# One fused transformer layer on one core: the hand-written order of all five engines laid out anew

## The chip, the cores and the metric

The kernel runs on one core of one Trainium2 chip. The metric is the device time of one launch in microseconds, the median of three runs. Five engines take part: TensorE (PE in the profile; its weight loads are PEld), VectorE (DVE), ScalarE (ACT), GpSimd (POOL) and SyncE (SP), which issues every DMA. Each engine has its own stream of instructions and runs it strictly in the order written; they meet only at semaphores.

## The reference, cut to what matters

For 32 images of 3x336x336: a tokenizer (16x16 patches, so 441 tokens of width 256), then one layer of two parts.

```python
h = patches @ W.T + b                                        # tokenizer
z = layernorm(h)
adj = the 32 nearest neighbours of each token in z           # a mask, 441 x 441
q, k, v = split(z @ Wqkv)                                    # 8 heads of 64
h = h + softmax(where(adj, q @ k.T * SCALE, -inf)) @ v @ Wout + bout
z = layernorm(h)
w = softmax((z @ W_x + b_x) @ W_slice / temperature)         # 64 slices for each head
token = (w.T @ (z @ W_fx + b_fx)) / (sum(w) + 1e-5)
out_slice = softmax(token @ W_q @ (token @ W_k).T * SCALE) @ (token @ W_v)
h = h + (w @ out_slice) @ W_out + b_out
```

## The kernel before

**Tiles.** An image has four row tiles of tokens (three of 128, a folded one of 57). The scores of the 8 heads come in 14 steps of two 128x441 tiles each, `score_step(B, 0)` to `(B, 13)`. Most matmuls run on float16 pairs: every operand is split into a high part, written by ACT, and a low part (value minus high), written by DVE or POOL, and a product takes three matmuls.

**Turns.** `over_images` (in `build`) runs `opening()`, then `body(Turn(n))` for n = 1 to 30, then `closing()`, on each engine. A body works on five images at once, in different stages: G (tokenizer), F (neighbours, first scores), B (attention), A (projection, logits, slice weights) and Z (slice attention, output). The order of the calls in `body` is the schedule: nothing else sets it. The next body begins where the last one ends, so the work of step 0 to 2 of an image lies at the end of one body and steps 3 to 13 in the next.

**One score step.** PE `score_step(B, s)` (L678 to L688) fills two of four score banks; DVE `row_minima` (L1678) adds the mask, writes `sm` and the row minimum; ACT `exps` (L1197) takes the exponential and the sum; DVE `recips` (L1685) the reciprocal; ACT `high_probs` (L1208) writes the high half; POOL `low_probs` (L2262 twice, then L2268 twice) writes `en` and the low half; SP `turn_probs` transposes the result by DMA, and PE `pv` (L711) multiplies it by v. Two steps share the buffers: `row_minima` of step s waits until `high_probs` and `low_probs`' L2262 of step s-2 have read `sm` (for step 1 of the next image that is step 13 of this one), and `high_probs` of step s waits until the transposes of step s-2 have landed.

**Around the change.** At a turn's end, DVE turns the neighbour scores of image F into the mask (`masks`, L1774) and normalizes A's slice tokens (`tokens`, L1836 to L1848); PE `token_tr` (L845) transposes those. POOL `low_sw` (L2324) writes the low half of A's slice weights, which PE `tokens` (L646 on `fx_h,sw_hl`) reads; POOL `low_z` (L2312) that of G's normalized tokens. After the projection, DVE `proj_moments` (L1800) gives the moments, POOL `root2` the scale, ACT `high_z2` (L1240, L1243) and POOL `low_z2` the normalized tokens for `logits` (L646 on `wlog_h,z2T`), and DVE `logits` and `logit_sums` (L1811 to L1829) the softmax that POOL `slice_weights` (L2342) waits for. SP `load(G, t)` copies patch tile t into one of two buffers once PE `tok(G, t-2)` has read it; `turn_z2` transposes z2; `store(Z)` writes the output.

**PSUM.** Two pairs of banks, `front` and `rest`, are handed round in the order of the tables `front_slots` and `rest_slots`; a group of matmuls waits until the group two places before it has been read.

Of the kernel before, what the change touches and what calls it, by code (L numbers as in the profile page):

```python
# [157 lines left out]
def build(nc, xt, wtok, btok, wqkv, wout, bout, wfx, bfx, wxT, bx, wslice, bslice, temp,  # L158
# [8 lines left out]
    with ctx:  # L167
# [53 lines left out]
        x2 = sb("x2", [P, NP])  # L221
# [69 lines left out]
        def pair_of_sems(slots):  # L291
# [108 lines left out]
        def _(sp):  # L400
# [97 lines left out]
            def body(turn):  # L498
                Z, A, B, F, G = turn.roles()
                if Z is not None:  # L500
                    turn_sw(Z, 0)
                if A is not None:
                    turn_probs(A, 11)
                if Z is not None:
                    turn_sw(Z, 1)
                if F is not None:
                    turn_z(F)
                if A is not None:
                    turn_probs(A, 12)
                if Z is not None:  # L510
                    turn_sw(Z, 2)
                if A is not None:
                    turn_probs(A, 13)
                if B is not None:
                    turn_probs(B, 0)
                if Z is not None:
                    turn_sw(Z, 3)
# [3 lines left out]
                if G is not None:  # L521
                    load(G, 0)
                if B is not None:
                    turn_probs(B, 3)
                    turn_probs(B, 4)
                if Z is not None:
                    store(Z)
                if G is not None:
                    load(G, 1)
                if B is not None:  # L530
                    turn_probs(B, 5)
                    turn_probs(B, 6)
                if G is not None:
                    load(G, 2)
                if B is not None:
                    turn_probs(B, 7)
# [4 lines left out]
                if G is not None:  # L541
                    load(G, 3)
                if B is not None:
                    turn_probs(B, 9)
                    turn_probs(B, 10)

            def opening():
# [5 lines left out]
                turn_z(first)  # L553
                load(second, 1)
                load(second, 2)
# [4 lines left out]
                load(third, 0)  # L560
# [3 lines left out]
                turn_probs(first, 4)  # L564
                turn_probs(first, 5)
                turn_probs(first, 6)
                load(third, 2)
                turn_probs(first, 7)
                turn_probs(first, 8)
                load(third, 3)  # L570
                turn_probs(first, 9)
                turn_probs(first, 10)

            def closing():
                a, b, c = [Turn(n) for n in (BATCH - 1, BATCH, BATCH + 1)]
                before, pre, last = [Image(n) for n in (BATCH - 3, BATCH - 2, BATCH - 1)]
                turn_sw(before, 0)
# [4 lines left out]
                turn_sw(before, 2)  # L582
                turn_probs(last, 0)
                turn_sw(before, 3)
# [5 lines left out]
                turn_probs(last, 6)  # L590
                turn_probs(last, 7)
                turn_z2(pre)
                store(before)
                turn_probs(last, 8)
                turn_probs(last, 9)
                turn_probs(last, 10)
                turn_sw(pre, 0)
                turn_probs(last, 11)
                turn_sw(pre, 1)
                turn_probs(last, 12)  # L600
                turn_sw(pre, 2)
                turn_sw(pre, 3)
                turn_probs(last, 13)
# [13 lines left out]
        def _(pe):  # L617
# [293 lines left out]
            def body(turn):  # L911
# [10 lines left out]
                if B is not None:  # L922
                    score_step(B, 3)
                    score_step(B, 4)
                if Z is not None:
                    token_scores(turn, Z)
                if A is not None:
# [18 lines left out]
                if Z is not None:  # L946
                    outputs(turn, Z, 0)
                    outputs(turn, Z, 1)
                    outputs(turn, Z, 2)
                if B is not None:  # L950
                    vals(turn, B, 3)
                if Z is not None:
                    outputs(turn, Z, 3)
                if B is not None:
                    qk(turn, B, "k", 3)
                if A is not None:
                    proj(turn, A, 0)
                    proj(turn, A, 1)
                    proj(turn, A, 2)
                    proj(turn, A, 3)  # L960
                if B is not None:
                    score_step(B, 7)
                    score_step(B, 8)
                if F is not None:
                    qk(turn, F, "q", 0)
                if B is not None:
                    pv(turn, B, 0)
                if G is not None:
                    tok(turn, G, 0)
                if B is not None:  # L970
                    score_step(B, 9)
# [3 lines left out]
                if B is not None:  # L975
                    score_step(B, 10)
# [1568 lines left out]
```

## Time and profile before

| | us |
|---|---|
| Median of 3 runs (2720.45 to 2725.14) | 2721.16 |
| The profiled execution, its time | 2724.26 |
| The profiled execution, its span | 2722.5 |
| PE busy, share of the span | 2567.4, 94% |
| DVE busy | 2357.9, 87% |
| POOL busy | 2181.5, 80% |
| ACT busy | 1915.2, 70% |
| DMA queue, share of 16 engines | 75.5% |
| Mean granted TensorE clock | 0.979 |

Busy is the union of an engine's instructions. The durations of matmuls include a modelled end, so PE at 98% of a stretch can still hold short stops. In a timeline row, the start, the duration of the row's instructions together, the engine, the line and the tiles (output<-inputs) are followed by the idle time just ahead of it and what ended it, where there was any.

### The profile page before, as it was taken

Reading aid. Unit: us, or ns where it says so; the run is one execution under the profiler, and the core shown is the slowest. Engines: PE = TensorE matmul, PEld = TensorE weight load, DVE = VectorE, ACT = ScalarE, POOL = GpSimd, SP = SyncE. Lnnn points to the kernel's source line nnn. Section 1 sums busy time; section 2 is a strip of 40 time slices with the busy share of each in tenths; the row PEclk is TensorE's granted clock in tenths of the full one; section 3 lists DMA queues with packets and bytes.
Section 4 is the critical chain, followed back from the end, with each engine's and each line's share of the span. In section 5 each row is a group of like instructions: output and inputs, shape, how many; then the busy total and the mean of one; then the engine's idle time right before and its main releaser. Section 6 shows DMA issues by size and latency. Waiting matters only on the chain. (4 is left out here: it accounts for less than half of the span.)

```text
span 2722.5 us, 63813 instructions
## 1 busy us (share of the span) xinstructions
PE 2567.4 (94%) x19106; PEld 1558.3 (57%) x19106; DVE 2357.9 (87%) x6801; ACT 1915.2 (70%) x4325; POOL 2181.5 (80%) x2596
## 2 busy tenths in 40 slices
PE   5889999999999999999999999999999999999875
PEld 3445656665655666665566656566656556665443
DVE  5788999999899999899999989989998999998742
ACT  1677777777777777777777777777777777777742
POOL 1688888888888888888888888888888888888741
PEclk8999999999999999999999999999999999999986
DMA  4687877788787788887878878877887787886741
GB/s 133 119 144 135 145 140 143 136 154 145 137 141 144 139 147 150 139 147 135 145 140 150 150 136 145 140 142 138 153 146 136 140 144 141 147 149 122 118 83 35
DMA packets 1345817, 372.58 MB, mean 137 GB/s; under 512 B 1255201, under 2 KB 1344065, under 8 KB 1345473
## 3 DMA queue, kind: packets, MB, share of 16 engines
q1 hardware_dynamic: 1345472, 368.49, 75.5%
q8 instruction: 155, 2.54, 0.4%
q14 instruction: 190, 1.55, 0.2%
HBM read 56.07 MB, written 14.45 MB: 26 GB/s over the span
## 5 line engine op out<-in xcount | busy, mean ns | idle before, releaser
L2268 POOL TENSOR_TENSOR probs<-en,probs 128x441 f16<-128x441 f32 x896 | 915.3, 1045 | 125.7 <-ACT probs L1208 121.5
L1197 ACT ACTIVATE sm<-sm,nmx 128x441 f32<-128x441 f32 x896 | 584.1, 655 | 226.8 <-DVE nmx L1678 226.6
L2262 POOL TENSOR_SCALAR en<-sm,rec 128x441 f32<-128x441 f32 x896 | 586.4, 668 | 162.2 <-DVE rec L1685 162.1
L1678 DVE CUSTOM_DVE_ANT_0 sm<-scores,mask 128x441 f32<-128x441 f32 x896 | 515.0, 612 | 78.2 <-PE scores L678 29.9
L1208 ACT ACTIVATE probs<-sm,rec 128x441 f16<-128x441 f32 x896 | 544.9, 656 | 53.2 <-DVE rec L1685 27.7
L721 PE MATMUL front<-wtok_s,patches 128*128 128x256 f32 x1536 | 370.3, 392 | 16.5 <-DMA patches<-xt 16.5
L721 PEld LDWEIGHTS front<-wtok_s,patches 128*128 128x128 f32 x1536 | 285.7, 192 | 90.8 <-issue 46.4
L1768 DVE MATCH_REPLACE8 score<-top,score 128x441 f32<-128x441 f32 x512 | 304.7, 603 | 0.0
L1766 DVE MAX8 top<-score 128x8 f32<-128x441 f32 x512 | 288.5, 605 | 1.2
L711 PE MATMUL rest<-probsT,v_h 128*64 128x441 f16 x2048 | 240.4, 355 | 13.1 <-DVE fx_l L1596 10.9
L646 PE MATMUL front<-zT,wqkv_h 128*128 128x441 f16 x512 | 181.3, 354 | 8.0 <-DVE q_l L1596 4.8
L648 PE MATMUL front<-zT,wqkv_l 128*128 128x441 f16 x512 | 180.0, 351 | 0.0
L647 PE MATMUL front<-zT,wqkv_h 128*128 128x441 f16 x512 | 179.9, 351 | 0.0
L2342 POOL TENSOR_TENSOR sw<-sw,lrec 128x512 f32<-128x512 f32 (+1 forms) x128 | 117.2, 937 | 69.9 <-DVE lrec L1829 69.9
L1197 ACT ACTIVATION_READ_ACCUMULATOR sm<-sm,nmx 128x1 f32 x896 | 169.4, 189 | 0.0
L711 PEld LDWEIGHTS rest<-probsT,v_h 128*64 128x64 f16 x2048 | 112.2, 110 | 98.9 <-issue 45.8
L678 PE MATMUL scores<-k_h,q_h 64*128 64x441 f16 x384 | 136.7, 356 | 5.9 <-DVE nmx L1678 4.3
L646 PE MATMUL rest<-wout_h,oT_h 128*128 128x256 f16 x512 | 139.6, 273 | 0.1
L647 PE MATMUL rest<-wout_l,oT_h 128*128 128x256 f16 x512 | 139.5, 273 | 0.0
L648 PE MATMUL rest<-wout_h,oT_l 128*128 128x256 f16 x512 | 139.5, 273 | 0.0
L679 PE MATMUL scores<-k_h,q_h 64*128 64x441 f16 x384 | 136.8, 356 | 0.0
L1249 ACT ACTIVATE sw_hl<-sw 128x512 f16<-128x512 f32 (+1 forms) x128 | 72.8, 569 | 87.5 <-POOL sw L2342 87.4
(238 smaller groups left out, 7155.1 us busy)
## 6 DMA issues: line engine op xcount, KB each, us to landing
patches<-xt SPq DMA_DIRECT2D x96, 384.0 KB, 4.2
probsT<-probs SPq DMA_TRANSPOSE x1024, 3.3
patches<-xt SPq DMA_DIRECT2D x64, 192.0 KB, 3.3
out<-res SPq DMA_DIRECT2D x32, 384.0 KB
swT<-sw_hl SPq DMA_TRANSPOSE x128, 3.2
out<-res SPq DMA_DIRECT2D x32, 57.0 KB
probsT<-wqkv SPq DMA_DIRECT2D x1, 1024.0 KB, 5.8
probsT<-wout SPq DMA_DIRECT2D x2, 512.0 KB, 8.5
```

What stands on the lines that cost most here:

```text
L646: mm(out_, lhs[0], rhs[0], start=first, stop=False)
L647: mm(out_, lhs[0], rhs[1], start=False, stop=False)
L648: return mm(out_, lhs[1], rhs[0], start=False, stop=last)
L711: last = mm(bank_[own, 0:TOKENS], v_[:, m, p * P + j * DH:p * P + (j + 1) * DH], probsT[:, 2 * (p % 2) + j, x * NT + m, 0:TOKENS], start=f ...
L721: last = mm(bank_[:, 0:E], patches[t % 2][:, k, :], wtok_s[:, k, :], start=(k == 0), stop=(k == KT - 1))
L1197: A_(sm[n][:, 0:TOKENS], sm[n][:, 0:TOKENS], ACT.Exp, scale=-1.0, bias=nmx[:, n:n + 1], accum_out=den[:, n:n + 1]).then_inc(exp_done, 1)
L1208: A_(probs[n][:, 0, 0:TOKENS], sm[n][:, 0:TOKENS], ACT.Copy, scale=rec[:, n:n + 1]).then_inc(high_done, 1)
L1678: V.tensor_tensor_reduce(out=sm[n][:, 0:TOKENS], in0=score_banks[n][:, 0:TOKENS], in1=mask[B.turn()][:, t, 0:TOKENS], scale=-SCALE, scalar ...
L1766: V.max(out=top8[:, i, :], in_=score[:, i, 0:TOKENS]).then_inc(knn_step, 1)
L1768: V.match_replace(out=score[:, i, 0:TOKENS], in_to_replace=top8[:, i, :], in_values=score[:, i, 0:TOKENS], imm_value=TAKEN).then_inc(knn_s ...
L2262: G_.tensor_scalar(en[j][:, 0:TOKENS], sm[n][:, 0:TOKENS], rec[:, n:n + 1], 1.0, ALU.mult, ALU.mult)\
L2268: G_.tensor_tensor(probs[n][:, 1, 0:TOKENS], en[j][:, 0:TOKENS], probs[n][:, 0, 0:TOKENS], ALU.subtract)\
```

## The change

No instruction is added or removed in the whole program, and none changes its shape. The order of the calls in `opening`, `body` and `closing` is another on each of the five engines. Some calls also cross from the end of one body to the start of the next (SP's `turn_probs` of step 10, ACT's `high_sw` and `fxs` of tile 2, POOL's `bias_h2`), and `front_slots` swaps its last two entries, as PE now issues `qk(F, "q", 2)` ahead of `norms(G)`. The core of the diff, from the bodies:

```diff
@@ front_slots
-                       ("G", "tok", 3), ("F", "k", 1), ("F", "q", 1), ("G", "x2", 0), ("F", "q", 2)]
+                       ("G", "tok", 3), ("F", "k", 1), ("F", "q", 1), ("F", "q", 2), ("G", "x2", 0)]
@@ SP, body
+                if A is not None:
+                    turn_probs(A, 10)
+                    turn_probs(A, 11)
+                if G is not None:
+                    load(G, 0)
+                    load(G, 1)
...
+                if G is not None:
+                    load(G, 2)
+                    load(G, 3)
                 if Z is not None:
                     store(Z)
...
                     turn_probs(B, 9)
-                    turn_probs(B, 10)
@@ PE, body, end
+                if F is not None:
+                    score_step(F, 0)
+                    qk(turn, F, "q", 2)
+                if A is not None:
+                    tokens(turn, A, 0)
+                if F is not None:
+                    score_step(F, 1)
                 if G is not None:
                     norms(turn, G)
...
```

PE also issues step 9 ahead of `qk(F, "q", 0)` and `tok(G, 0)`, step 12 ahead of `logits(A, 0)`, and step 13 ahead of `fxs(A, 2)` instead of behind it. On POOL `bias_h2` moves from between `low_probs` 9 and 10 to between 2 and 3 of the next body.

**DVE where a turn ends.** Steady turn; each L1678 pair is one tile of `row_minima`, here of step 1 of image F; `mask` is `masks(F, 1)`, `snorm` and `token` are `tokens(A)`. Before:

```order
L1596 TENSOR_TENSOR oT_l<-rest,oT_h 128x441
L1774 SCALAR_TENSOR_TENSOR mask<-score,off_s 128x441 x2
L1678 ISA sm,nmx<-scores,mask 128x441
L1678 ISA nmx 128x1
L1678 ISA sm,nmx<-scores,mask 128x441
L1678 ISA nmx 128x1
L1685 RECIPROCAL rec<-den 128x2
L1596 TENSOR_TENSOR q_l<-front,q_h 128x441
L1836 TENSOR_SCALAR snorm<-rest 128x2 x2
L1841 RECIPROCAL snorm<-snorm 128x2 x2
L1848 TENSOR_TENSOR token<-rest,snorm 64x2x64 x4
```

Now:

```order
L1594 TENSOR_TENSOR oT_l<-rest,oT_h 128x441
L1594 TENSOR_TENSOR q_l<-front,q_h 128x441
L1676 ISA sm,nmx<-scores,mask 128x441
L1676 ISA nmx 128x1
L1676 ISA sm,nmx<-scores,mask 128x441
L1676 ISA nmx 128x1
L1772 SCALAR_TENSOR_TENSOR mask<-score,off_s 128x441 x2
L1683 RECIPROCAL rec<-den 128x2
L1834 TENSOR_SCALAR snorm<-rest 128x2 x2
L1839 RECIPROCAL snorm<-snorm 128x2 x2
L1846 TENSOR_TENSOR token<-rest,snorm 64x2x64 x4
```

The masks stood ahead of `row_minima` of step 1 and stand behind it now; `q_l` of pair 2 has gone the other way, from behind it to ahead of it. The tokens are last in both.

**ACT after the projection.** `sm,den` is `exps`, `sw<-h` and `sw_hl<-sw` are `high_z2`, `q_h` is `high_q(F, 0)`, `oT_h` is `high_out`. Before, from `exps(B, 7)`:

```order
L1197 ACTIVATE sm,den<-sm,nmx 128x441 x2
L1259 ACTIVATE q_h<-front 128x441
L1240 ACTIVATE sw<-h,nb,rstd 128x256 x2
L1243 ACTIVATE sw_hl<-sw 128x2x2x128
L1197 ACTIVATE sm,den<-sm,nmx 128x441 x2
L1208 ACTIVATE probs<-sm,rec 128x441 x2
L1212 ACTIVATE oT_h<-rest 128x441
L1240 ACTIVATE sw<-h,nb,rstd 128x256 x2
L1243 ACTIVATE sw_hl<-sw 128x2x2x128
L1197 ACTIVATE sm,den<-sm,nmx 128x441 x2
```

Now, from `high_probs(B, 6)`:

```order
L1204 ACTIVATE probs<-sm,rec 128x441 x2
L1208 ACTIVATE oT_h<-rest 128x441
L1236 ACTIVATE sw<-h,nb,rstd 128x256 x2
L1239 ACTIVATE sw_hl<-sw 128x2x2x128
L1193 ACTIVATE sm,den<-sm,nmx 128x441 x2
L1255 ACTIVATE q_h<-front 128x441
L1204 ACTIVATE probs<-sm,rec 128x441 x2
L1236 ACTIVATE sw<-h,nb,rstd 128x256 x2
L1239 ACTIVATE sw_hl<-sw 128x2x2x128
L1193 ACTIVATE sm,den<-sm,nmx 128x441 x2
L1204 ACTIVATE probs<-sm,rec 128x441 x2
L1193 ACTIVATE sm,den<-sm,nmx 128x441 x4
```

`exps` of step 7 stood ahead of both halves of `high_z2` and step 8 between them; now `high_out(B, 0)` and the first half come ahead of step 7, and the second half ahead of step 8.

**POOL where a turn ends.** `res` is `low_z(G, ...)`, `sw_hl` is `low_sw(A, ...)`, `en` and `probs` together one `low_probs`. Before:

```order
L2312 TENSOR_TENSOR res<-zf,res 128x2x2x128
L2300 TENSOR_TENSOR x2row<-rstd 128x4
L2302 TENSOR_TENSOR x2row<-x2row,mv 128x4
L2306 TENSOR_TENSOR x2diag<-identf_s,x2row 128x512
L2324 TENSOR_TENSOR sw_hl<-sw,sw_hl 128x512
L2312 TENSOR_TENSOR res<-zf,res 128x2x2x128
L2262 TENSOR_SCALAR en<-sm,rec 128x441 x2
L2268 TENSOR_TENSOR probs<-en,probs 128x441 x2
L2324 TENSOR_TENSOR sw_hl<-sw,sw_hl 128x256
L2262 TENSOR_SCALAR en<-sm,rec 128x441 x2
```

Now:

```order
L2312 TENSOR_TENSOR res<-zf,res 128x2x2x128
L2300 TENSOR_TENSOR x2row<-rstd 128x4
L2302 TENSOR_TENSOR x2row<-x2row,mv 128x4
L2306 TENSOR_TENSOR x2diag<-identf_s,x2row 128x512
L2312 TENSOR_TENSOR res<-zf,res 128x2x2x128
L2324 TENSOR_TENSOR sw_hl<-sw,sw_hl 128x512
L2324 TENSOR_TENSOR sw_hl<-sw,sw_hl 128x256
L2262 TENSOR_SCALAR en<-sm,rec 128x441 x2
L2268 TENSOR_TENSOR probs<-en,probs 128x441 x2
```

Both `low_sw` now follow `low_z(G, 1)` and come ahead of `low_probs` of step 12, which had stood between them.

## Rows read from the trace of the kernel before

**Rows 1.** Busy us by stretch: PE, PEld, DVE, ACT, POOL (x instructions), PEclk, DMA share, GB/s.
```profile
1022.48:1102.55 80.07, 78.82 (x598) 48.06 (x597) 72.92 (x214) 59.48 (x136) 68.01 (x82) 1.00 0.81 143
221.72:2464.29 2242.57, 2203.52 (x16690) 1347.16 (x16688) 2041.79 (x5911) 1666.55 (x3781) 1905.15 (x2269) 1.00 0.80 143
2464.29:2722.50 258.21, 196.42 (x1446) 114.56 (x1444) 147.77 (x427) 134.37 (x299) 144.27 (x168) 0.87 0.52 89
```

**Rows 2.** Timeline of PE: its stops in the turn from 1022.48 to 1102.55 us.
```profile
1027.12 0.22 PE L646 MATMUL rest<-fx_h,sw_hl 128*128 128x129 f16 x1 [0.52 <-POOL sw_hl L2324]
...
1079.28 0.38 PE L646 MATMUL rest<-wlog_h,z2T 128*128 128x512 f16 x1 [0.15 <-DMA z2T<-sw_hl]
...
1100.19 0.94 PE L711 MATMUL rest<-probsT,v_h 128*64 128x441 f16 x8 [0.39 <-DVE fx_l L1596]
```

**Rows 3.** Who waited for whom, 221.72 to 2464.29 us: total us, times, longest.
```profile
POOL sw L2342 <- DVE lrec L1829: 47.2, 28, 1.8
...
PE rest L646 <- POOL sw_hl L2324: 14.8, 28, 0.5
...
ACT probs L1208 <- DMA probsT<-probs: 9.0, 19, 0.9
```

**Rows 4.** Timeline of POOL where a turn ends and the next begins.
```profile
1100.96 1.17 POOL L2324 TENSOR_TENSOR sw_hl<-sw,sw_hl 128x512 f16<-128x512 f32 x1
1102.08 1.17 POOL L2312 TENSOR_TENSOR res<-zf,res 128x512 f16<-128x512 f32 x1
1103.21 1.26 POOL L2262 TENSOR_SCALAR en<-sm,rec 128x441 f32<-128x441 f32 x2
...
1106.39 0.68 POOL L2324 TENSOR_TENSOR sw_hl<-sw,sw_hl 128x256 f16<-128x256 f32 x1
1107.04 2.07 POOL L2262 TENSOR_SCALAR en<-sm,rec 128x441 f32<-128x441 f32 x2
```

**Rows 5.** Timeline of ACT, DVE and PE at the same place.
```profile
1100.66 0.63 ACT L1226 ACTIVATE res<-zf 128x512 f16<-128x512 f32 x1
...
1106.49 1.58 DVE L1774 SCALAR_TENSOR_TENSOR mask<-score,off_s 128x441 bf16<-128x441 f32 x2
1108.63 0.62 DVE L1678 CUSTOM_DVE_ANT_0 sm<-scores,mask 128x441 f32<-128x441 f32 x1 [0.55 <-issue]
...
1110.76 1.21 DVE L1848 TENSOR_TENSOR token<-rest,snorm 64x128 f32<-64x128 f32 x4
...
1112.16 0.60 PE L845 MATMUL rest<-identf_s,token 128*128 128x128 f32 x4
```

**Rows 6.** Timeline of ACT after the attention projection.
```profile
1063.13 0.66 ACT L1197 ACTIVATE sm<-sm,nmx 128x441 f32<-128x441 f32 x1 [4.53 <-DVE nmx L1678]
...
1064.44 0.52 ACT L1259 ACTIVATE q_h<-front 128x441 f16<-128x441 f32 x1
1064.86 1.08 ACT L1240 ACTIVATE sw<-h,nb,rstd 128x256 f32<-128x256 f32 x2
...
1066.51 0.65 ACT L1197 ACTIVATE sm<-sm,nmx 128x441 f32<-128x441 f32 x1
```

**Rows 7.** Timeline of DVE from the projection's moments to the logits.
```profile
1062.09 0.38 DVE L1800 BATCH_NORM_AGGREGATE mv<-bn 128x2 f32<-128x6 f32 x4
...
1069.32 2.56 DVE L1774 SCALAR_TENSOR_TENSOR mask<-score,off_s 128x441 bf16<-128x441 f32 x2
...
1082.65 1.28 DVE L1811 TENSOR_REDUCE lmax<-rest 128x8 f32<-128x512 f32 x2
```

**Rows 8.** Timeline of POOL: a wait in its softmax steps, and its `bias_h2`.
```profile
1050.03 1.25 POOL L2262 TENSOR_SCALAR en<-sm,rec 128x441 f32<-128x441 f32 x2 [2.51 <-DVE rec L1685]
...
1079.73 2.36 POOL L2336 TENSOR_TENSOR h<-h,bout_s 128x1024 f32<-128x1024 f32 x1
```

**Rows 9.** Timeline of SP; then the issue of image copies, with us to landing.
```profile
1078.79 1.24 SPq L425 DMA_DIRECT2D patches<-xt  x2
...
patches<-xt SPq DMA_DIRECT2D x84, 384.0 KB, 4.2
```

More of the change, by code:

```diff
@@ L590, in closing @@
                 turn_probs(last, 6)
+                turn_z2(pre)
                 turn_probs(last, 7)
-                turn_z2(pre)
-                store(before)
                 turn_probs(last, 8)
@@ L1374, in body @@
                 if B is not None:
+                    high_v(turn, B, 2)
                     exps(B, 4)
                     high_q(B, 3)
+                    high_probs(B, 4)
                     exps(B, 5)
-                    high_probs(B, 4)
+                    exps(B, 6)
                     high_v(turn, B, 3)
-                    exps(B, 6)
+                    high_probs(B, 5)
                     high_k(B, 3)
-                    high_probs(B, 5)
                     high_probs(B, 6)
+                    high_out(B, 0)
+                if A is not None:
+                    high_z2(A, 0)
+                if B is not None:
                     exps(B, 7)
@@ L1386, in body @@
                     high_q(F, 0)
-                if A is not None:
-                    high_z2(A, 0)
                 if B is not None:
-                    exps(B, 8)
                     high_probs(B, 7)
-                    high_out(B, 0)
                 if A is not None:
@@ L1408, in body @@
                     logit_exp(A, 1)
+                if B is not None:
+                    exps(B, 11)
+                if A is not None:
                     high_sw(A, 0)
@@ L1417, in body @@
                     high_k(F, 1)
+                if A is not None:
+                    fxs(turn, A, 0)
                 if B is not None:
@@ L2056, in opening @@
                 neighbours(first, 0, 3)
+                tok(b, second, 0)
                 neighbours(first, 0, 4)
@@ L2114, in opening @@
-                low_q(second, 0)
                 recips(first, 7)
                 row_minima(first, 8)
+                neighbours(second, 0, 7)
+                low_out(first, 0)
+                row_minima(first, 9)
+                recips(first, 8)
+                low_q(second, 0)
+                masks(second, 0)
                 tok(c, third, 0)
-                masks(second, 0)
-                recips(first, 8)
+                row_minima(first, 10)
                 gram(c, second, 2)
-                row_minima(first, 9)
@@ L2122, in opening @@
-                gram(c, second, 3)
-                row_minima(first, 10)
                 recips(first, 9)
@@ L2353, in body @@
                     low_probs(B, 2)
+                if Z is not None:
+                    bias_h2(Z)
+                if B is not None:
                     low_probs(B, 3)
@@ L2433, in closing @@
                 low_probs(pre, 13)
+                bias_h2(before)
                 low_probs(last, 0)
@@ L2458, in closing @@
                 low_sw(pre, 3)
+                low_probs(last, 12)
                 low_probs(last, 13)
```

502 lines of the change are left out of this document (238 added, 264 removed).

## The prediction

> **What bounds the kernel now.** I read the busy time by stretch first. From 221.72 to 2464.29 us lie 28 turns of 80.09 us each, 82% of the span, so the body decides; the closing after it takes 258.21 us. In a turn PE is busy 78.82 of 80.07 us, DVE 72.92, POOL 68.01, ACT 59.48, and the TensorE clock is granted in full, 1.00, the level of 2.4 GHz [rows 1]. PE is thus the bound, and what an order can win is its stops. Second, PE's timeline through that turn: it stops at 1027.12 for POOL's slice weights (0.52), at 1079.28 for the transposed z2 (0.15) and at 1100.19 for a bank that DVE frees with `low_fx` (0.39) [rows 2]. With some 0.2 elsewhere these are the 1.25 us of the turn in which PE is not busy. Third, who waited for whom: the stop for the slice weights is there in all 28 turns, 14.8 us together, while the waits of ACT's `probs` for landed transposes come to 9.0 us and are none of PE's own; POOL waits 47.2 us for `lrec` [rows 3]. That last one matters: POOL goes from `lrec` without a rest through slice weights, `low_probs` and the normalization of the next image, so a loop PE, DVE, POOL, ACT, PE closes once a turn, and its delays count as much as PE's work.
>
> The profiled execution took 2724.26 us around a span of 2722.5; the median of the runs is 2721.16, 3.1 below it. My sum is made against 2724.26, and 3 is taken off at the end.
>
> **What is removed.** Nothing is computed less: every count stays. PE changes its tile shape equally often in both bodies, so its work stays 80.07 less its stops. The slice weights' stop should go: both `low_sw` now come ahead of `low_probs` 12. POOL's first `low_z` and squares end at 1100.96; ACT's high half for the second `low_z` ends at 1100.66 + 0.63 = 1101.29 [rows 5], so POOL waits 0.3, then does `low_z` (1.1), `low_sw` (1.1) and the short one (0.65), ending at about 1104.2 instead of 1107.04 [rows 4]. PE comes for it 2.1 us earlier than before (the norms, L728, and two score steps now follow the first tokens), at about 1104.5. So 0.58 us a turn is gained there (the row's 0.52 and the shadow of the modelled end). The stops of 0.15 and 0.39 are behind the loop above and change with it.
>
> **What is added, first place: the turn's end on DVE.** `row_minima` of step 1 writes the `sm` that POOL's `en` of step 13 reads. POOL reached that `en` at 1107.04 [rows 4] and now does the same work ahead of it plus the 0.3 us wait: 1107.4. Its first half takes some 0.65, so DVE may begin at 1108.1 and, by the second half, end at 1109.3. In the order before, DVE did the masks (1.58) in just that time and began the row minima at 1108.63 [rows 5]; now the masks follow. 1109.3 + 1.55 (masks) + 1.7 (reciprocal, snorm and tokens, from 1110.76 less 0.5 to 1111.97) gives 1112.6, and PE's `token_tr` about 1112.7 instead of 1112.16 [rows 5]. That eats the 0.58 and costs **+0.6**: PE, ready at 1111.9, stops 0.8. Bounds: the two masks took 1.58 at one place and 2.56 at the other [rows 5, 7], so the term is 0.6 to 1.5. Queued behind the masks are the tokens and, behind those, the next image's `gram`; behind PE's `token_tr` is everything. The low end of the term takes the row of this very mask.
>
> The page "SBUF — State Buffer" of the Trainium skill (section "SBUF: two separate sides") says that VectorE and GpSimd hold a shared port pair as an exclusive lock for a whole instruction, so that the loser blocks. The rows agree that a mask's time depends on what stands beside it, 1.58 or 2.56; by that rule the masks, now beside POOL's L2268 as the slow pair was, would take 2.56 and the term would be 1.5.
>
> **Second place: from the projection to the logits.** The moments are done at 1062.47 [rows 7], POOL's `root2` ends some 1.9 later, so `high_z2` can begin at about 1064.5. Before, ACT used the time for `exps` 7 from 1063.13, which takes 1.31 (to 1064.44), and `high_z2`'s half from 1064.86 to 1066.51, 1.65 [rows 6]. Now `high_out(B, 0)` and that half come first, and `exps` 7 runs from 1066.15 to 1067.46. DVE's `recips(B, 7)` stands behind `row_minima` 8 and DVE gets there at 1066.15: it sits idle 1.4. Then q (0.42), `high_probs` 7 (1.1), the second half (1.65) and `exps` 8 (1.31) bring `recips(B, 8)` to 1072.0, where DVE waits 0.7 again. From there to the logits the old order spends 1082.65 - 1069.32 = 13.33 us [rows 7], of which a `row_minima` (1.07), a `low_out` (0.52) and 0.08 now lie ahead of the masks: 11.66 with the masks at 2.56, 10.7 at 1.58. DVE is at the logits at 1082.7 to 1083.7, before 1082.65. PE needs more: `tok(G, 1)` takes the bank of `gram` 2, which DVE now empties at 1072.05 + 1.55 + 1.07 + 0.53 = 1075.2; with `tok` (2.7), steps 11 and 12 (1.3), k (1.1) and two logits (3.0) tile 1 is done at 1083.4 instead of 1082.3, since step 12 now comes ahead. The first maxima can be taken while PE does tile 1, which wins back 0.7. **+0.4** a turn, and 1.4 with the slow masks.
>
> **The rest.** `bias_h2` (2.36 on POOL) goes ahead of `low_probs` 3, and POOL waits 2.51 for `rec` ahead of `low_probs` 4 [rows 8]: hidden; without that cover `low_probs` 6 and `root2` would be 2.4 late. On SP, `load(G, 0)` and `load(G, 1)` come a half turn earlier into buffers long read: no cost. `load(G, 2)` now stands behind `turn_probs(B, 8)`: at about 1078.8, where `load(G, 3)` stood, its two issues taking 1.24; a copy lands after 4.2 [rows 9], at 1083.0, and `tok(G, 2)` wants it at about 1083.4: hidden by 0.4. `turn_probs(B, 9)` is queued behind both copies and the store, and ACT's `high_probs` 11 waits for it, but only at about 1090: hidden. The ends: PE is busy 196.42 of 258.21 us in the closing [rows 1]; there `turn_z2` now precedes `turn_probs` 7, which may win up to 3, and the opening's swaps are of the same few tenths either way: 0, with -5 to +5 for the range.
>
> **The sum.** +0.6 + 0.4 = 1.0 us a turn; with the 28 turns of the stretch and the one at its edge, 29 us: 2724.3 + 29 = 2753, less 3: **2750 us**. Both terms stand at their lower ends, since DVE has 7.1 us of idle time a turn that a delay can eat into.
>
> **The rivals.**
> - *The stops go and nothing takes their place* (faster). The place is again `token_tr`: if POOL's `en` of step 13 is done by 1107.5 or the masks take under 0.8, DVE is in time, and from there on each turn is shorter by the 0.58, plus 0.1 to 0.2 of the stops of 0.15 and 0.39 [rows 2]: 0.7 a turn, 20 us, 2701. For it: an order laid out for all engines at once has each wait weighed against the others, and my path is followed from the old times, where errors of 0.1 add up to a delay. Against it: the wait for `en` and ACT's late `exps` 7 are in the rows' own numbers. 25%.
> - *It cancels* (no change): DVE's idle time takes up the second place, and the first costs what the removed stop gave. 2721. 13%.
> - *The slow masks* (slower by more): both masks at 2.56, 2.9 a turn, 84 us: 2805. Its halfway case, 1.9 a turn, is 2776. 15%, and the forecast with terms near mine 40%.
> - *Late patches* (slower): if `turn_probs(B, 8)` lets `load(G, 2)` go later than 1079.2, `tok(G, 2)` stops for the copy. Its price is what one more pair of issues ahead of it takes, 1.24 [rows 9], less the 0.4 of slack, so 0.8 a turn and 24 us over what else holds; by itself 2745. 7%.
> - *The change doesn't do what it says*: room for later landings is worth little here, since the waits that it is to avoid are 9.0 us of ACT in 28 turns, off PE's path [rows 3]. This lies inside the case of no change.
>
> **How the numbers follow.** A measurement of this kernel tells about 0.2%, 5 us, from no change. Slower by more: 40 + 15 + 7 = 62%. Within: 13%. Faster by more: 25%. The range reaches down to the faster rival's 2701 and up to the halfway case of the slow masks with the ends' 5 and some more, 2795; beyond it lie the full price of the slow masks and a larger gain, 2 in 10. The likeliest case's own range is 2735 to 2776.
>
> **What would show it.** Right: turns of 81.1 us between marks of L728; a new stop of PE ahead of `token_tr` (L845) of about 0.8, put down to DVE's tokens; no stop of the slice weights' product for `sw_hl`; a DVE wait of over 1 us of `recips` for ACT's `exps` once a turn; ACT's long wait (4.53) for `nmx` ahead of `exps` 7 gone. Wrong: turns of 80.1 or less; `token_tr` without a wait; PE stopping for `patches` each turn, which is the late copy; or POOL late at `root2`, which would make `bias_h2` the cause.

## The result, and the profile after

The changed kernel takes 2810.48 us (median of 4 runs, 2808.96 to 2811.96) where the kernel before takes 2721.41 beside it: a ratio of 1.0321, with a 95% interval of 1.0309 to 1.0334. The forecast was 2750, the range 2701 to 2795. The sign was right and the size was not: 89 us are lost, not 29, and the time lies above the range.

The busy time by stretch comes first: PE, PEld, DVE, ACT, POOL, PEclk, DMA share, GB/s. The lines are one steady turn, the 28 turns between marks, and the closing; they answer to [rows 1].

```profile
1061.57:1144.13 82.56, 79.21 (x598) 48.27 (x596) 73.29 (x212) 60.02 (x136) 67.83 (x83) 1.00 0.78 139
236.00:2548.26 2312.26, 2217.96 (x16690) 1351.59 (x16689) 2053.01 (x5909) 1676.13 (x3781) 1898.65 (x2270) 1.00 0.78 138
2548.26:2810.20 261.94, 193.80 (x1410) 112.78 (x1408) 145.68 (x415) 131.30 (x290) 142.51 (x165) 0.86 0.48 87
```

The turn is 82.56 us instead of 80.07, with the same 598 matmuls, at the same full clock. The 28 turns together took 2242.57 us before and take 2312.26 now: 69.7 of the 87.7 us by which the span grew. The other 18.0 lie in what comes ahead of the first mark (221.72 before, 236.00 now) and behind the last (258.21 and 261.94). The mark itself has moved within the turn: from it to `token_tr` PE took 9.61 us before, of which 0.58 went to its stop for `sw_hl`, and takes 5.72 now up to the new stop. So about 3.3 us of work have gone from behind the last mark to ahead of the first, and of the 18.0 about 11 belong to the opening and about 7 to the closing (an estimate from these rows).

PE is not busy for 3.35 us of the turn, where it was 1.25. That is 2.10 of the 2.49 us; the other 0.39 is busy time with the same 598 matmuls (79.21 against 78.82). The durations contain a modelled end, and no row tells how much of the 0.39 is real. PE's timeline shows where it stops, and answers to [rows 2]:

```profile
1068.36 0.63 PE L838 MATMUL rest<-identf_s,token 128*128 128x128 f32 x4 [1.07 <-DVE token L1846]
...
1112.58 2.83 PE L714 MATMUL front<-wtok_s,patches 128*128 128x256 f32 x12 [1.16 <-DVE score L1749]
...
1136.69 0.41 PE L759 MATMUL rest<-wfx_h,z2T 128*64 128x256 f16 x4 [0.43 <-DVE fx_l L1594]
1137.86 0.94 PE L704 MATMUL rest<-probsT,v_h 128*64 128x441 f16 x8 [0.21 <-DVE fx_l L1594]
...
1140.55 0.34 PE L671 MATMUL scores<-k_h,q_h 64*128 64x441 f16 x1 [0.26 <-DVE q_l L1594]
```

L838 is `token_tr`, which by the forecast was to stop for 0.8; it stops for 1.07. The stop for `sw_hl` is gone, as forecast. The largest stop of the turn, 1.16 ahead of `tok(G, 1)` (L714), is for `score` of `gram` 2, where the forecast counted only 0.4 in all. POOL's `en` of step 13 and DVE's timeline at the first place:

```profile
1062.56 1.25 POOL L2262 TENSOR_SCALAR en<-sm,rec 128x441 f32<-128x441 f32 x2
...
1063.33 0.62 DVE L1676 CUSTOM_DVE_ANT_0 sm<-scores,mask 128x441 f32<-128x441 f32 x1 [0.88 <-issue]
...
1064.48 2.15 DVE L1772 SCALAR_TENSOR_TENSOR mask<-score,off_s 128x441 bf16<-128x441 f32 x2
...
1067.00 1.21 DVE L1846 TENSOR_TENSOR token<-rest,snorm 64x128 f32<-64x128 f32 x4
```

The row minima wait 0.88, until the first half of `en` is about done. (The profile puts this wait down to "issue", as it does that of 0.55 in [rows 5]; that it is the wait for `en` follows from the order and the times.) The masks come behind them and take 2.15, not the 1.58 of [rows 5], and only then the tokens follow. At the second place:

```profile
1104.41 0.17 DVE L1683 RECIPROCAL rec<-den 128x2 f32<-128x2 f32 x1 [1.45 <-ACT sm L1193]
...
1108.88 0.17 DVE L1683 RECIPROCAL rec<-den 128x2 f32<-128x2 f32 x1 [0.73 <-ACT sm L1193]
1108.96 1.16 DVE L1772 SCALAR_TENSOR_TENSOR mask<-score,off_s 128x441 bf16<-128x441 f32 x2
1110.66 0.62 DVE L1676 CUSTOM_DVE_ANT_0 sm<-scores,mask 128x441 f32<-128x441 f32 x1 [0.55 <-POOL en L2262]
...
1111.82 1.14 DVE L1749 SCALAR_TENSOR_TENSOR score<-front,x 128x441 f32<-128x441 f32 x2
```

`recips` 7 and 8 wait 1.45 and 0.73 for ACT's `exps`, almost to the digit what was forecast (1.4 and 0.7). Between them and `gram` 2 (the last row) stand the masks and the minima of step 10, which wait another 0.55 for POOL's `en`. The waits of 27 steady turns (total us, times, longest) say which stops are PE's own. They also show that POOL now waits 4.2 us a turn for `lrec`, where it was 1.7; they answer to [rows 3]:

```profile
POOL sw L2342 <- DVE lrec L1827: 114.3, 27, 4.3
...
PE front L714 <- DVE score L1749: 31.4, 27, 1.2
PE rest L838 <- DVE token L1846: 28.9, 27, 1.1
```

### The profile page after: what moved, and what is told of

Read it like the earlier page. It is cut to its first block and busy times, and to the rows that moved or that the text cites. A ratio compares the mean times of both kernels' runs of the same rounds, so it can differ in the third digit from the quotient of the medians.

```text
span 2810.2 us, 63813 instructions
## 1 busy us (share of the span) xinstructions
PE 2586.5 (92%) x19106; PEld 1565.2 (56%) x19106; DVE 2368.8 (84%) x6801; ACT 1925.4 (69%) x4325; POOL 2174.8 (77%) x2596
## 3 DMA queue, kind: packets, MB, share of 16 engines
q14 instruction: 190, 1.55, 0.2%
## 5 line engine op out<-in xcount | busy, mean ns | idle before, releaser
L2268 POOL TENSOR_TENSOR probs<-en,probs 128x441 f16<-128x441 f32 x896 | 914.8, 1044 | 65.7 <-ACT probs L1204 65.5
L2262 POOL TENSOR_SCALAR en<-sm,rec 128x441 f32<-128x441 f32 x896 | 591.3, 673 | 239.0 <-DVE rec L1683 228.6
L714 PE MATMUL front<-wtok_s,patches 128*128 128x256 f32 x1536 | 363.7, 387 | 57.2 <-DVE score L1749 39.3
L714 PEld LDWEIGHTS front<-wtok_s,patches 128*128 128x128 f32 x1536 | 290.6, 193 | 118.5 <-issue 68.5
L704 PE MATMUL rest<-probsT,v_h 128*64 128x441 f16 x2048 | 240.4, 356 | 10.9 <-DVE fx_l L1594 7.9
L704 PEld LDWEIGHTS rest<-probsT,v_h 128*64 128x64 f16 x2048 | 112.2, 110 | 101.4 <-issue 50.9
L1208 ACT ACTIVATE oT_h<-rest 128x441 f16<-128x441 f32 x128 | 67.8, 530 | 129.2 <-PE rest L704 129.2
L1273 ACT ACTIVATE sw<-sw 128x512 f32<-128x512 f32 (+1 forms) x128 | 72.6, 576 | 121.5 <-DVE sw L1814 121.5
L671 PE MATMUL scores<-k_h,q_h 64*128 64x441 f16 x384 | 136.8, 356 | 12.6 <-DVE q_l L1594 7.9
L1683 DVE RECIPROCAL rec<-den 128x2 f32<-128x2 f32 x448 | 70.5, 158 | 84.7 <-ACT sm L1193 84.7
```

Of the source, the lines that this page charges most:

```text
L704: last = mm(bank_[own, 0:TOKENS], v_[:, m, p * P + j * DH:p * P + (j + 1) * DH], probsT[:, 2 * (p % 2) + j, x * NT + m, 0:TOKENS], start=f ...
L714: last = mm(bank_[:, 0:E], patches[t % 2][:, k, :], wtok_s[:, k, :], start=(k == 0), stop=(k == KT - 1))
L2262: G_.tensor_scalar(en[j][:, 0:TOKENS], sm[n][:, 0:TOKENS], rec[:, n:n + 1], 1.0, ALU.mult, ALU.mult)\
L2268: G_.tensor_tensor(probs[n][:, 1, 0:TOKENS], en[j][:, 0:TOKENS], probs[n][:, 0, 0:TOKENS], ALU.subtract)\
```

## The experiments

A turn's length below is the distance of two neighbouring marks (the `x2diag` product, L728 before and L721 in the changed kernel) in the steady part, as most turns have it. In the kernel before and in the changed one the mean of the 28 turns is the same within 0.02. In several of the others a few turns are up to 1.8 us longer, and the mean is 0.1 to 0.2 above the length given.

### The two places, and SyncE's order

The first four kernels start from the changed kernel. One puts the masks back ahead of the minima:

```diff
 # DVE body of the changed kernel
+masks(F, 1)
 row_minima(F, 1)
-masks(F, 1)
```

> The changed kernel with one call moved back on DVE: masks(F, 1) ahead of row_minima(F, 1), as it stood before the change. Theory 1 (DVE reaches the tokens late because the masks no longer fill its wait for POOL's step 13): PE's stop ahead of token_tr, 1.07 us a turn, goes, and the turn falls from 82.56 to 81.5 or a little below, the time from 2810 to about 2778. Rival (the delay sits in the loop elsewhere, DVE is late for another reason or another wait takes the place): the stop moves by less than 0.3 us and the time stays within 8 us of 2810.

Measured: 2770.85 us (ratio to the kernel before 1.0179, 1.0164 to 1.0194), turn 81.31. The stop ahead of `token_tr` is gone from the waits and 1.25 us a turn come back, a little more than the first theory asked. DVE's timeline in this kernel tells where part of the cost had been:

```profile
1049.85 0.61 DVE L1676 CUSTOM_DVE_ANT_0 sm<-scores,mask 128x441 f32<-128x441 f32 x1
...
1051.44 1.22 DVE L1772 SCALAR_TENSOR_TENSOR mask<-score,off_s 128x441 bf16<-128x441 f32 x2
1053.21 0.62 DVE L1676 CUSTOM_DVE_ANT_0 sm<-scores,mask 128x441 f32<-128x441 f32 x1 [0.55 <-issue]
...
1054.82 1.21 DVE L1846 TENSOR_TENSOR token<-rest,snorm 64x128 f32<-64x128 f32 x4
```

In front of the minima the same masks take 1.22 instead of 2.15, and the tokens begin 4.17 us behind the mark (1050.65) instead of 5.43 (1067.00 - 1061.57): 1.26 us, the whole price. Of that, 0.93 is the masks' own time.

Behind the last mark, too, this one edit brings much. The stretch was 261.94 us in the changed kernel, and the mark stands at the same place in both:

```profile
2517.08:2772.94 255.86, 186.97 (x1410) 110.76 (x1408) 144.54 (x415) 131.21 (x290) 143.32 (x165) 0.89 0.48 89
```

The next undoes ACT's part of the second place:

```diff
 # ACT body of the changed kernel
+exps(B, 7)
 high_out(B, 0)
 high_z2(A, 0)
-exps(B, 7)
```

> The changed kernel with one call moved on ACT: exps(B, 7) ahead of high_out(B, 0) and the first half of high_z2, as it stood before the change. Theory 2 (DVE's recips of steps 7 and 8 wait for exps that are queued behind high_out and high_z2, so gram 2 leaves its bank late and tok(G, 1) stops): DVE's wait of 1.45 us for step 7 goes, that of step 8 (0.73) stays or grows to about 1.1, PE's stop of 1.16 us ahead of tok(G, 1) goes, the turn falls by 0.9 to 81.7 and the time to about 2784. Rival (DVE has slack there; the loop runs over the late z2 instead, which this edit puts back by 0.3 us): 2805 to 2818.

> Both moves together. If the two places are two separate delays of one loop, their gains add: the turn at about 80.6, the time at about 2752, which leaves 30 us over the kernel before for the rest of the new order. If they share one cause or hide one another, the gain is that of the larger one alone, 2775 to 2785.

Measured: 2804.17 us (1.0300, 1.0285 to 1.0315) with `exps` 7 alone and 2768.29 us (1.0172, 1.0155 to 1.0189) with both edits: 6 us beside the changed kernel and 2.6 beside the last, where the intervals overlap but the turn is 81.09 instead of 81.31. The theory that ACT's late `exps` 7 held the bank fell, and with it the 2752 for both edits. The waits of the first of the two kernels:

```profile
PE front L714 <- DVE score L1748: 37.1, 27, 1.6
...
DVE rec L1682 <- ACT sm L1193: 24.9, 55, 0.5
```

DVE's wait for ACT fell from 1.45 to 0.5 at most, and PE's stop for `score` grew, from 1.2 to 1.6. The timeline shows what took the gain:

```profile
1104.71 1.17 POOL L2317 TENSOR_TENSOR sw_hl<-sw,sw_hl 128x512 f16<-128x512 f32 x1
1104.85 2.04 DVE L1771 SCALAR_TENSOR_TENSOR mask<-score,off_s 128x441 bf16<-128x441 f32 x2
1107.44 0.62 DVE L1675 CUSTOM_DVE_ANT_0 sm<-scores,mask 128x441 f32<-128x441 f32 x1 [0.55 <-issue]
```

The masks now begin 0.14 us behind POOL's `low_z2` (L2317) and take 2.04. In the changed kernel they begin 1.0 behind it, at its end, and take 1.16. The minima behind them wait their 0.55 as before.

> The changed kernel with the whole of SP's order (opening, body, closing) as it was before the change; the four other engines keep the new order. Rival theory for the loss (the bunched copies make transposes land later and that slows the turn): faster by more than 10 us. Theories 1 and 2 (the loss is in compute engines' order, landings are off the path though ACT waits up to 3.2 us for them): 2805 to 2815.

This one is the changed kernel with SyncE's whole order, opening, body and closing, of the kernel before (`setb(sync)`; no other line). Measured: 2812.54 us (1.0331, 1.0316 to 1.0347). The later landings cost nothing that shows in the time, and bring nothing.

### What holds the bank of `gram` 2

```diff
 # DVE body
+gram(F, 2)
 row_minima(B, 10)
-gram(F, 2)
 gram(F, 3)
```

> The changed kernel with both places mended (masks(F,1) ahead of row_minima(F,1), exps 7 ahead of high_out(B,0)) took 2768.3 us and still stopped PE for 1.3 us a turn ahead of tok(G,1), for a score of gram. Here VectorE reads gram 2 ahead of the minima of step 10, not behind them. Theory, the bank of gram 2 is held by what VectorE does ahead of it (masks(F,0), then the minima of step 10, which wait for GpSimd's step 10): the stop falls by the 1.2 to 1.7 us that those minima and their wait take, the turn by about 1.0 (81.1 to 80.1), the time by 28 us to about 2740. Rival, the stop is set by the recips of step 8, which wait for ScalarE behind its high_z2: then the gram comes no more than 0.5 us earlier than the masks allow and the time falls by less than 10 us. Second rival, the minima of step 10 then come late for PE's next score steps: time unchanged at 2768.

> The changed kernel (2810.5 us) with one edit: VectorE reads gram 2 ahead of the minima of step 10. masks(F,1) and ScalarE's exps 7 stay where the change has them. Theory, the second place is those minima and their wait for GpSimd and not exps 7: the stop ahead of tok(G,1) falls by about 1 us, the time by 22 to 28 us to 2782 to 2788. Rival, exps 7 is a second lock on the same bank, so that the gram alone brings under 10 us and only both bring what the last pair of kernels showed (25 us on top of 2.5).

> The changed kernel with gram 2 ahead of the minima of step 10 and masks(F,1) ahead of the minima of step 1; exps 7 stays late. The kernel with exps 7 mended as well took 2743.0 us. Theory, exps 7 is worth next to nothing: 2743 to 2748. Rival, it holds recips 7 and so the bank: 2755 or more.

Measured: with masks and `exps` 7 mended as well, 2743.01 us (1.0082, 1.0067 to 1.0097); as the only edit of the changed kernel, 2787.88 us (1.0239, 1.0224 to 1.0254), 22.6 less than the changed kernel; with the masks but not `exps` 7 mended, 2748.02 us (1.0094, 1.0079 to 1.0109). In the one with this edit alone DVE reads `gram` 2 right behind the masks, though `recips` 7 and 8 still wait as long as in the changed kernel, and PE's stop for `score` is gone from its timeline:

```profile
1092.78 0.17 DVE L1683 RECIPROCAL rec<-den 128x2 f32<-128x2 f32 x1 [1.45 <-ACT sm L1193]
...
1097.24 0.17 DVE L1683 RECIPROCAL rec<-den 128x2 f32<-128x2 f32 x1 [0.73 <-ACT sm L1193]
1097.33 1.16 DVE L1772 SCALAR_TENSOR_TENSOR mask<-score,off_s 128x441 bf16<-128x441 f32 x2
1098.52 0.62 DVE L1749 SCALAR_TENSOR_TENSOR score<-front,x 128x441 f32<-128x441 f32 x1
```

Seven kernels with the three edits on or off give a turn each, in us:

| mended | turn | with `gram` 2 first |
|---|---|---|
| nothing | 82.56 | 81.63 |
| masks | 81.31 | 80.38 |
| masks and `exps` 7 | 81.09 | 80.24 |
| `exps` 7 | 82.40 | not run |

The edits add up: masks 1.25 (1.25, 1.31 and 1.25 in the three pairs), `gram` 2 0.93 (0.93, 0.93, 0.85), `exps` 7 0.16 (0.16, 0.22, 0.14). Together they are 2.32 of the 2.47 us that separate the turn from 80.09. What is left is 0.15, or 0.35 by the mean of the 28 turns (80.44). The rows of the 28 turns, to be laid beside the second of [rows 1], are those of the kernel with all three mended and of the one without `exps` 7:

```profile
233.08:2485.30 2252.22, 2210.41 (x16691) 1350.44 (x16689) 2051.91 (x5909) 1675.69 (x3781) 1912.15 (x2270) 1.00 0.80 142
237.09:2491.53 2254.44, 2216.45 (x16690) 1349.43 (x16688) 2022.84 (x5909) 1676.00 (x3781) 1909.57 (x2270) 1.00 0.80 142
```

PE is idle 1.49 and 1.36 us a turn in these, and 1.39 before: as much as ever, though the stop for `sw_hl` is gone. It is busy 78.94 and 79.16 us a turn with the same matmuls, against 78.70 before. So in the second kernel all that is left of the loss in the steady turns is busy time of PE; no run shows which part of it is real and which the modelled ends.

### The small stops at the turn's end, and late patches

```diff
 # DVE body, over the kernel with all three mended
+low_fx(A, 1)
 row_minima(B, 13)
-low_fx(A, 1)
 low_fx(A, 2)
 ...
+low_q(F, 1)
 neighbours(F, 1, 6)
-low_q(F, 1)
```

> As the last kernel, and on VectorE also low_fx(A,1) ahead of the minima of step 13 and low_q(F,1) ahead of neighbours(F,1,6). Theory, the three small stops at the end of the turn (0.42 and 0.21 us for fx_l, 0.26 for q_l) are VectorE's order there: 0.42 and 0.26 go, the turn falls by 0.4 to 0.6, the time by another 11 to 17 us. Rival, the low part of the slices waits for ScalarE's high part, not for its place on VectorE: the time of the last kernel within 3 us.

> The changed kernel with masks, exps 7, gram 2, low_fx(A,1) and low_q(F,1) mended on VectorE and ScalarE (2746.1 us, PE waits 28 us in 27 turns for patches of the next image), and SyncE's whole order of the kernel before. Theory, once VectorE's stops are gone the late loads of the change's SyncE order are the next bound: those 28 us go, the turn falls from 80.2 to 79.3, the time to about 2720, and with SyncE's opening order perhaps some of the 14 us of the opening too. Rival, other landings (transposes of the probabilities) then come later and PE waits for them: 2740 or more.

Measured: 2746.07 us (1.0091, 1.0075 to 1.0106), and with SyncE's old order on top 2747.77 us (1.0091, 1.0076 to 1.0106). Both theories missed; the rivals' times nearly came, but not for their reasons. In the kernel with all three mended PE waited 8.9 us for `fx_l` ahead of L759, 6.3 ahead of `pv` (L704), 7.2 for `q_l` and 7.9 for patches. Now the first of these is gone and the second has taken its place; `q_l` still has 5.5. The waits of the first of the two kernels:

```profile
PEld front L714 <- DMA patches<-xt: 20.5, 25, 1.8
...
PE rest L704 <- DVE fx_l L1593: 16.7, 28, 0.9
PE front L714 <- DMA patches<-xt: 9.1, 17, 1.3
```

PE's own stops for patches are thus 9.1 us, not the 28 of the second expectation; PEld's 20.5 are those of its weight loads. With SyncE's old order no wait for patches is listed, and the waits for `fx_l` are larger:

```profile
PE rest L711 <- DVE fx_l L1600: 20.2, 28, 1.0
...
PE rest L646 <- DVE fx_l L1600: 12.7, 28, 0.5
```

The turn is 80.2 in all three. A wait in this list is only the last of several that end close together: when it is taken away, the next is nearly as long.

### The removed stop, alone in the old order

```diff
 # POOL body of the kernel before
 squares(G)
+low_z(G, 1)
 low_sw(A, 2)
-low_z(G, 1)
+low_sw(A, 3)
 low_probs(B, 12)
-low_sw(A, 3)
```

> The kernel before, with GpSimd's low_sw(A,2) and low_sw(A,3) behind low_z(G,1) and both ahead of low_probs(B,12), as the change has it. Theory of the prediction, the slice weights' stop of PE (0.52 us a turn) is GpSimd's low_probs(B,12) in front of them and goes by this alone: turn shorter by 0.3 to 0.5, time 2707 to 2713. Rival, low_probs 12 and 13 now come later and PE stops for what hangs on them: 2722 within 3 us. Second rival: the low copies wait for ScalarE's reciprocals anyway, stop unchanged.

Measured: 2736.49 us (1.0057, 1.0040 to 1.0073), turn 80.47. The one part of the change that was to win makes the old kernel slower by 0.4 us a turn. None of the three expectations had that. PE's stop for `sw_hl` is gone. But POOL's `en` of step 12 now comes behind both `low_sw`, DVE's row minima of step 0 of the next image wait for it, and PE's score step for them. The first row is DVE's timeline, the fence behind it the waits of the steady turns:

```profile
1026.75 0.62 DVE L1678 CUSTOM_DVE_ANT_0 sm<-scores,mask 128x441 f32<-128x441 f32 x1 [1.35 <-POOL en L2262]
```

```profile
DVE sm L1678 <- POOL en L2262: 38.7, 28, 1.6
...
PE scores L678 <- DVE nmx L1678: 11.9, 28, 0.7
```

Before, that wait of DVE's was 0.75 a turn; it is 1.38 now. PE also stops 0.25 a turn for the tokens, which it did not before. The stop was moved, not removed.

### The masks' place in the old order

```diff
 # DVE body of the kernel before
-masks(F, 1)
 row_minima(F, 1)
+masks(F, 1)
 recips(F, 0)
```

> The kernel before (2721 us) with one edit of the change: VectorE's masks(F,1) behind the minima of step 1. Theory, the first place costs the same under the old order, about 1.2 us a turn: 2750 to 2760. Rival, in the old order there is slack ahead of the token transposes (the slice weights' stop of 0.52 us lies just there), so that under 0.8 us a turn is left: 2735 to 2745. Second rival, no cost: 2721.

Measured: 2764.08 us (1.0150, 1.0133 to 1.0167), turn 81.50, so 1.4 us a turn. The place costs as much in the old order, if not more. The masks take 2.15 us there in 8 of the 28 turns and 2.3 in 19. PE's stops are spread: the largest is for `q_l` of pair 2, which stands behind the masks in this kernel, a smaller one is ahead of `token_tr`, and that for `sw_hl` is what it was before:

```profile
PE front L646 <- DVE q_l L1596: 20.5, 28, 0.8
PE rest L646 <- POOL sw_hl L2324: 14.8, 28, 0.5
...
PE rest L845 <- DVE token L1848: 7.0, 28, 0.3
```

### Where DVE has slack

These kernels are the kernel before with a pair of MAX8 more on DVE, into a tile of its own that nothing reads:

```diff
+def again(img, g, r):
+    for i in range(2):
+        dve.wait_ge(knn_step, img.count(4 * KNN_STEPS, 2 * (g * KNN_STEPS + r) + i + 1))
+        V.max(out=spare[:, i, :], in_=score[:, i, 0:TOKENS])
...
 neighbours(F, 1, 4)     # in the other kernel: neighbours(F, 0, 4)
+again(F, 1, 4)          # in the other kernel: again(F, 0, 4)
```

> The kernel before, and on VectorE one more pair of MAX8 a turn (1.1 us, result unused) behind neighbours(F,1,4), in the last third of the turn, where VectorE is busy 29.1 of 30.5 us. Theory, VectorE bounds that third together with PE, so its time is lost whole there: 0.8 to 1.2 us a turn, 2745 to 2756. Rival, PE alone bounds and VectorE's 7 us of idle time a turn cover it: 2722 within 4 us.

> The same pair of MAX8 behind neighbours(F,0,4), in the first half of the turn, where VectorE is busy 34.9 of 39.5 us. Theory, the slack is there: under 0.3 us a turn, 2720 to 2730. Rival, VectorE's order has no slack anywhere: as the last kernel.

Measured: late 2725.05 us (1.0014, 1.0005 to 1.0023), turn 80.11; early 2748.58 us (1.0103, 1.0088 to 1.0118), turn 80.90. The theory had it the wrong way round. Late, where DVE is busy nearly all the time, 1.1 us more a turn cost 5 us in all; early, where it idles more, most of them is lost in each turn. The late kernel's turn from 1019.78 has one PE stop left, and it is larger than all those of the kernel before together:

```profile
1094.22 0.39 PE L647 MATMUL rest<-wfx_h,z2T 128*128 128x512 f16 x1 [1.53 <-DVE fx_l L1597]
```

The stops of 0.52, 0.15 and 0.39 of [rows 2] have gone into it. The early kernel has a new one in each turn, ahead of the output products, for a bank that DVE's `outputs` frees, and keeps the old ones:

```profile
1061.48 0.28 PE L647 MATMUL rest<-sw,swT 128*128 128x256 f16 x1 [0.68 <-DVE res L1892]
```

### The opening

> The changed kernel with both places mended (2768.3 us) and the opening's order of the kernel before on PE, VectorE, ScalarE and GpSimd; SyncE's opening, the steady order and the closing stay the changed kernel's. Theory, the opening's own order costs the 14.3 us by which the first steady mark came later in the changed kernel: the time falls by 8 to 14 us, to about 2757. Rival, the first turns are late because of SyncE's opening order or of the steady order that they run into: time within 3 us of 2768.

> The kernel before (2722 us) with the change's opening order on all five engines (SyncE's last transposes of step 10 added, VectorE's low_q(second,2) left behind the minima of step 1, where the old steady order wants it); the steady order and the closing are the old ones. Theory, the opening's own order is what made the first steady mark 14.3 us late: 2732 to 2738. Rival, the lateness comes from the new steady order that the first turn runs into: 2722 within 3 us.

The first puts the `opening()` of the kernel before on PE, DVE, ACT and POOL into the kernel with masks and `exps` 7 mended; the second puts the changed kernel's `opening()` on all engines into the kernel before, with the exceptions that its expectation names. Measured: 2770.43 us (1.0177, 1.0162 to 1.0192), against 2768.29 without; and 2733.86 us (1.0048, 1.0032 to 1.0065), 13.9 more than the kernel before, with turns of 80.05. In front of the old steady order the new opening thus costs 13.9 us; in front of the new one the old opening wins nothing. In the traces the first steady mark comes at 221.7 us before, at 233.8 in the second kernel, and at 233.6 and 233.7 in the mended kernel without and with the old opening. In the first of the two kernels the last mark that the opening itself sets is only 2.4 us late (154.4 against 152.0). The rest comes where the old opening meets the new steady order and PE stops 4.51 us (the row below). In the second kernel that mark is 9.1 us late already (161.1). How much of the 13.9 is the new opening's own, and how much its meeting with an order that it was not made for, no run shows.

```profile
160.03 0.55 PE L639 MATMUL front<-zT 128*128 128x441 f16 x1 [4.51 <-DVE q_l L1593]
```

Up to the first steady mark PE's stops are spread in both orders. In the changed kernel there are 10.20 for `x2diag`, 5.36 for `score`, 3.46 and 3.56 for `k_l` and 3.03 for `v_l`; the kernel before has 9.26 for `x2diag`, 4.84 for `hX` and twice 3.50 for `nmx`. No single one was taken out by itself.

## Why the prediction was wrong

By its own steps:

- **What bounds the kernel.** That PE's stops are what an order can win or lose held for most of it: PE's idle time went from 80.07 - 78.82 to 82.56 - 79.21 us, 2.10 of the 2.49. That they can be taken out one by one, each at its own size, did not hold.
- **What is removed: 0.58 a turn, with PE's work as it was.** This is the first step that failed. The stop for `sw_hl` went, as forecast, but the turn did not get shorter by it: without its two bad places it is 80.24, where the forecast's sum has 80.07 - 0.58 = 79.49. Missing: 0.75. Two things stand in its place. Other stops took over, for `fx_l`, patches and `q_l`: PE idles 1.49 us a turn there and 1.39 before. And PE is busy 0.25 longer, 0.46 in the kernel without `exps` 7 mended; the forecast put this at nothing, since the tile shapes change equally often in both orders. They do, 32 times a turn by the traces, but its busy time did not stay. In the old order the same move of POOL's lengthens the turn by 0.4. There `low_probs` 12 and its `en` lose more than `low_sw` wins; the forecast followed the `en` of step 13 alone. In the new order this is not what is left: in the 28 turns DVE's row minima wait 6.6 us for `en`, and 20.2 put down to "issue", with all three mended, where it was 21.1 and 16.2 before.
- **First place.** The mechanism was right and the price near: 0.58 + 0.6 = 1.18 was forecast over a turn without the stop, and undoing it gave 1.25. Part of this is luck. The masks take 2.15 where the sum has 1.55, the low one of its bounds of 1.58 and 2.56. Against this, DVE's minima begin 3.96 us ahead of the time at which PE is ready for `token_tr`, where the forecast's own figures have 3.5. For these figures also disagree: a gain of 0.58 has PE ready at 1111.6 and not at 1111.9, and the stop would have been 1.1 and not 0.8. It is 1.07.
- **Second place: 0.4, measured 1.07** (0.93 for `gram` 2 behind the minima, about 0.16 for `exps` 7), inside its bounds of 0.4 to 1.4. This term was mis-sized. The waits of `recips` were forecast rightly and are not what matters: they lie ahead of the masks, and with ACT alone mended the masks became slower by 0.88, so that 6 us were won in all. What counts is the `row_minima` now ahead of `gram` 2, with a wait of 0.55 for POOL's `en` in it that was not in the sum; the masks' 1.16 instead of 1.55 gave most of that back. The forecast had PE late by 1.1, close to what came, and then took off 0.7 for maxima that start early; by the sum this 0.7 did not come. I took the low end because DVE is idle 7.1 us a turn; the added pair of MAX8 shows that such idle time helps at one place and not at another.
- **The ends: 0, within 5.** They cost 18.0, about 11 in the opening and about 7 in the closing. It was the second failed step; I judged the opening's swaps by eye and read no row for them. In the opening it is the new order or its meeting with the steady one. In the closing it is mostly the first place again: with the masks back, 6.1 of the 7 are gone (261.94 to 255.86). SyncE's new order wins there, as the forecast allowed ("up to 3"): with the old one the closing is 263.6 instead of 261.9 in the changed kernel and 258.4 instead of 254.5 with all of DVE's and ACT's edits, in one trace each.
- **The rest.** `bias_h2` was hidden, as forecast: POOL still waits 2.29 and 2.72 us for `rec` between it and `root2`. So were the loads: SyncE's old order changed nothing (2812.5). The copy for `tok(G, 2)` was rightly seen to have little room: once the stops ahead of it are gone PE waits for it, 9.1 us in 17 of the steady turns.

The misses add up. A turn of 80.07 + 1.0 = 81.07 was forecast and 82.56 came: 1.49, of which 0.75 is the gain that did not come, 0.67 the second place and 0.07 the first. Times 28 this is 41.7 us. The ends cost 18.0 where the sum had 1.0 for the turn at the edge, so that 58.7 are missing in all. The profiled execution took 2811.96 us, 59.0 more than the 2753 that the forecast had for it.

Of the rivals the slow masks at 2805 came nearest in time, but by another way: `masks(F, 0)` got faster, not slower, 1.16 instead of 2.56, since POOL works on its `en` there and not on `probs`. The rule quoted from the Trainium skill, in "SBUF — State Buffer", "SBUF: two separate sides", made the first pair 2.56 and the term 1.5, which is 2.1 before the 0.58 is taken off. The trace has 2.15 and 1.25: the rule's end was the nearer for the duration, the forecast's for the sum.

**Still open:** how much of PE's longer busy time is real; why every mended order ends at 80.24 to 80.38 us a turn while PE has 78.8 to 79.2 us of work; how the loss of the opening divides. No version here is faster than the kernel before.

## What to carry to other kernels

A stop that the trace shows on the bounding engine is not a sum that an edit can collect: ask which wait is the next tightest behind it, and test the edit alone in the old order before counting on it. In both places here the loss lay at an instruction whose result or whose bank the bounding engine asks for next: the tokens, and the read of `gram` 2. Look at what stands ahead of such an instruction, and at whose wait stands in it, and not at an engine's idle time as a whole. Price the opening and the closing from rows, too: with 32 images they made a fifth of the loss here.

## What the runs showed of the hardware

- A pair of masks on DVE takes 1.16, 1.22, 1.58, 2.04, 2.15, 2.3 or 2.56 us for one and the same pair of instructions, by what POOL does beside it. In the changed kernel the 2.15 overlaps POOL's `probs` (L2268), which takes 2.40 there instead of 2.01, and the 1.16 overlaps its `en` (L2262), which takes 1.91 instead of 1.25. The two rows of POOL, and the row of its `probs` beside the masks of 2.56 in the kernel before:

```profile
1063.77 2.40 POOL L2268 TENSOR_TENSOR probs<-en,probs 128x441 f16<-128x441 f32 x2
...
1109.24 1.91 POOL L2262 TENSOR_SCALAR en<-sm,rec 128x441 f32<-128x441 f32 x2
```

```profile
1069.03 2.39 POOL L2268 TENSOR_TENSOR probs<-en,probs 128x441 f16<-128x441 f32 x2
```

  So the overlap is paid by both engines in one pairing and mostly by POOL in the other. In both slow pairs the masks end 0.46 us behind POOL's `probs` (1066.63 and 1066.17, 1071.88 and 1071.42), as they would if their second tile waited for it. Which instruction started first differs between the pairings as well, and no run holds one of the two fixed. The move of the masks past a row minimum changed their partner, and 0.93 of its 1.25 us is that; `exps` 7 mended laid `masks(F, 0)` beside the whole of POOL's `low_z2` (2.04) and so brought nearly nothing.
- 1.1 us of DVE work added in each turn cost 28.6 us in one place and 5.1 in another, in a kernel in which DVE idles 7 us a turn, and the place with the less idle time was the cheap one.
